# Prologue of a one-core adaLN block placed anew: inputs in parts, modulation in two parts, new orders on four engines

**Profile.** One profiled execution on the slowest core, in us unless ns is written; L12 is line 12 of the kernel. 1 busy time (PEld: TensorE's weight loads), 2 busy tenths in 40 slices (PEclk: granted clock), 3 DMA queues, 4 the chain that ended last, 5 costly groups with the idle time before them and its releaser, 6 DMA issues.

```text
span 722.0 us, 11698 instructions
## 1 busy us (share of the span) xinstructions
PE 672.1 (93%) x4133; PEld 596.4 (83%) x4133; DVE 564.9 (78%) x1110; ACT 458.9 (64%) x746; POOL 453.9 (63%) x515
## 2 busy tenths in 40 slices
PE   5885787999999999999999999999999999899995
PEld 4674665998998989898898989898998988798884
DVE  3755668978788878978888878978798866988974
ACT  1443726586776768585866768675967767556662
POOL 2036456567668777577667778677766775757552
PEclk9998868999999999999999999999999999999998
DMA  5340001001020200211020201111010101010000
GB/s 207 135 153 15 23 0 67 0 23 52 1 95 8 61 8 8 88 24 52 0 96 9 66 1 38 59 23 52 0 38 11 42 1 37 1 38 1 37 30 30
DMA packets 13146, 29.45 MB, mean 41 GB/s; under 512 B 1344, under 2 KB 8592, under 8 KB 12064
## 3 DMA queue, kind: packets, MB, share of 16 engines
q1 hardware_dynamic: 12944, 28.64, 11.8%
q10 hardware_dynamic: 144, 0.06, 0.0%
HBM read 20.25 MB, written 8.45 MB: 40 GB/s over the span
## 4 chain that ended last, share of the span: by engine, by line
PE 51%; DVE 25%; ACT 12%; issue 6%; POOL 4%; DMA 2%; DVEq 0%; SPq 0%; POOLq 0%; ACTq 0%
PE U L1033 5%; PE U L1031 5%; PE U L1032 5%; PE Y L1031 5%; PE Y L1032 4%; PE Y L1033 4%; PE Q L1033 3%; PE Q L1031 3%; PE Q L1032 3%; DVE a_lo L893 3%; ACT er L533 3%; DVE xn_b L866 3%; DVE wk L880 3%; DVE zv L904 2%; DVE hT_lo L787 2%
## 5 line engine op out<-in xcount | busy, mean ns | idle before, releaser
L429 POOL TENSOR_SCALAR wk<-wk,cst 128x512 f32<-128x512 f32 x128 | 92.8, 726 | 150.6 <-DVE wk L887 149.9
L1031 PE MATMUL Y<-w_hi,a_hi 128*128 128x256 f32 x512 | 147.3, 288 | 3.5 <-DVE a_lo L893 3.4
L1033 PE MATMUL Y<-w_hi,a_lo 128*128 128x256 f32 x512 | 144.8, 283 | 0.0
L1032 PE MATMUL Y<-w_lo,a_hi 128*128 128x256 f32 x512 | 144.6, 282 | 0.0
L578 ACT ACTIVATE nt<-U,cst 128x512 int32<-128x512 f32 x128 | 87.6, 685 | 67.2 <-PE U L1033 67.2
L584 ACT ACTIVATE wk<-wk,cst 128x512 f32<-128x512 f32 x128 | 92.5, 723 | 49.3 <-DVE wk L880 49.2
L887 DVE SCALAR_TENSOR_TENSOR wk<-wk,gcoef,U 128x512 f32<-128x512 f32 x128 | 94.3, 736 | 32.9 <-ACT wk L584 32.6
L893 DVE SCALAR_TENSOR_TENSOR a_lo<-wk,a_hi 128x512 fp32r<-128x512 f32 x128 | 109.1, 852 | 7.3 <-ACT a_hi L592 7.3
L1031 PE MATMUL U<-h_hi,w_hi 128*128 128x512 f32 x256 | 108.6, 424 | 4.5 <-DVE wk L887 2.9
L880 DVE SCALAR_TENSOR_TENSOR wk<-U,nt 128x512 f32<-128x512 f32 x128 | 87.1, 680 | 31.6 <-ACT nt L578 31.5
L1031 PEld LDWEIGHTS Y<-w_hi,a_hi 128*128 128x128 f32 x512 | 96.7, 189 | 9.9 <-DVE a_lo L893 6.0
(11 more groups left out here) (163 smaller groups left out, 1545.2 us busy)
## 6 DMA issues: line engine op xcount, KB each, us to landing
xr<-in_L_attn_x SPq DMA_DIRECT2D x8, 1024.0 KB, 4.8
out<-xr SPq DMA_DIRECT2D x16, 512.0 KB, 2.6
xr<-in_L_ffn_W SPq DMA_DIRECT2D x2, 1024.0 KB, 6.8
qk_b<-full_rows SPq DMA_DIRECT2D x7, 256.0 KB, 3.6
q_ring<-in_L_wmod SPq DMA_DIRECT2D x1, 1536.0 KB, 6.3
ga_b<-full_rows SPq DMA_DIRECT2D x8, 128.0 KB, 2.7
bv_b<-full_rows SPq DMA_DIRECT2D x8, 128.0 KB, 3.0
go_b<-full_rows SPq DMA_DIRECT2D x8, 128.0 KB, 3.6
```

What stands on the lines that cost most here:

```text
L429: gp.tensor_scalar(wk[:, f % 4, :], wk[:, f % 4, :], 1.0, cst[:, c // FC // GPB, FC + f:FC + f + 1], ALU.mult, ALU.add).then_inc(tb_s, 1)
L1031: pe.matmul(out, a[0], b[0], start=first, stop=False)
L1032: pe.matmul(out, a[0], b[1], start=False, stop=False)
L1033: return pe.matmul(out, a[1], b[0], start=False, stop=last)
```

**Starting point.**

| | before |
|---|---|
| median of 3 runs | 724.99 us (723.72 to 725.04) |
| profiled execution, its own time | 723.75 us |
| its span in the trace | 722.0 us |
| TensorE busy | 672.1 us (93%) |
| VectorE busy | 564.9 us (78%) |
| ScalarE busy | 458.9 us (64%) |
| GpSimd busy | 453.9 us (63%) |
| chain of work that ended last | TensorE 51%, VectorE 25%, ScalarE 12%, issue 6%, GpSimd 4%, DMA 2% |

**Reference program.**

```python
# x (8,1024,256), c (8,256), wmod (256,1536), 16 heads of 16, d_ff 1024
mod = (silu(c) @ wmod).reshape(8, 6, 1, 256)
sa, ca, ga, sb, cb, gb = (mod[:, i] for i in range(6))
ga = (2*(ga >= 0) - 1) * maximum(abs(ga), 0.25)      # gb the same
h = layernorm(x) * (1 + ca) + sa
q, k, v = elu(h@Wq + bq) + 1, elu(h@Wk + bk) + 1, h@Wv + bv    # by head
kv, k_sum = sum_n k v^T, sum_n k
att = ((q @ kv) / (q . k_sum + 1e-6)) @ Wo + bo
x = x + ga * att
h = layernorm(x) * (1 + cb) + sb
hid = h @ W1 + b1
act = relu(hid + (cos(th)*w_re + sin(th)*w_im) * w_im * sin(th + 0.1*hid) * 0.1)
out = x + gb * (act @ W2 + b2)
```

**Change tried.** x of batch row 0 is loaded in two halves, the first ahead of everything but c; the columns of the modulation matrix are loaded as 0 to 511 (shift and scale of the attention) and 512 to 1535, into other parts of the same ring; the modulation is computed in two parts. x of batch row 1 is loaded ahead of W1. On GpSimd `rstd_a(2)` stands ahead of the features of group 0, `rstd_a(3)` and the first two `pre_add` ahead of the features of group 1, and the last two `pre_add` ahead of `rstd_b(0)`. VectorE, ScalarE and TensorE get written-out orders in place of the loop over H. A few waits are added where the new order needs them. The windows are not touched. On GpSimd the helper functions only move up in the text. Cut diff:

```diff
 # sync: loads
-            sp.dma_start(wm, wmod.rearrange("(k p) n -> p k n", p=P)).then_inc(ld_wm, 16)
-            sp.dma_start(xr[:, 0, :, :], x_v[0]).then_inc(x_in, 16)
+            sp.dma_start(xr[:, 0, 0:TPG, :], x_v[0, :, 0:TPG, :]).then_inc(x_half, 16)
+            sp.dma_start(wm_a, wmod_v[:, :, 0:2 * D]).then_inc(ld_wm, 16)
             for i, w in enumerate((Wq, Wk, Wv)):
...
+            sp.dma_start(xr[:, 0, TPG:ROWS, :], x_v[0, :, TPG:ROWS, :]).then_inc(x_in, 16)
+            sp.dma_start(wm_b, wmod_v[:, :, 2 * D:6 * D]).then_inc(ld_wb, 16)
...
+            sp.wait_ge(x_in, 16)
+            sp.dma_start(xr[:, 1, :, :], x_v[1]).then_inc(x_in, 16)
             sp.wait_ge(wqkv_hi_s, 1)
             sp.wait_ge(wqkv_lo_s, 1)
             sp.wait_ge(bias_mm, 2)
             sp.dma_start(stage_w1, W1.rearrange("(k p) n -> p k n", p=P)).then_inc(ld_w1, 16)
-            sp.wait_ge(x_in, 16)
-            sp.dma_start(xr[:, 1, :, :], x_v[1]).then_inc(x_in, 16)
 # gpsimd
             rstd_a(0)
             rstd_a(1)
+            rstd_a(2)
             feature_k(0)
             feature_q(0, 0, 0)
-            rstd_a(2)
+            pre_add(0, 0, 0)
+            rstd_a(3)
+            pre_add(1, 0, 1)
             feature_k(1)
             feature_q(1, 0, 1)
-            rstd_a(3)
-            pre_add(0, 0, 0)
-            pre_add(1, 0, 1)
+            feature_q(2, 1, 0)
             feature_k(2)
-            feature_q(2, 1, 0)
             q_times_ksum(1, 0, 1)
+            pre_add(2, 1, 0)
+            pre_add(3, 1, 1)
             rstd_b(0)
             q_scale(1, 0, 1)
-            pre_add(2, 1, 0)
-            pre_add(3, 1, 1)
             post_add(0, 0, 0)
 # scalar: the loop over H becomes
+            negative_part(0, 0)
+            hT_high(1, 0, 1, U, h_early[1])
+            copy_v(0, 0)
+            hT_high(1, 1, 1, U, h_early[1])
+            negative_part(0, 1)
+            negative_part(0, 2)
+            negative_part(0, 3)
+            exps(0, 0)
+            copy_v(0, 1)
+            exps(0, 1)
+            hT_high(2, 0, 0, U, h_early[0])
+            act.wait_ge(ld_w1, 16)
+            act.activation(w1_hi[:, :, :], stage_w1, ACT.Copy).then_inc(w1_hi_s, 1)
...
+            copy_qT(0, 1, U)
+            act.wait_ge(ld_w2, 16)
+            act.activation(w2_hi[:, :, :], stage_w2, ACT.Copy).then_inc(w2_hi_s, 1)
             h2_high(0, 0, 0, U)
+            negative_part(3, 0)
 # vector
+            modulation(0, Q[1][:, 0:2 * DC * BATCH])
+            theta_in_turns()
             stats_a(1, 0, 1)
-            theta_in_turns()
+            hT_low(0, 0, 0, U, h_early[0])
+            hT_low(0, 1, 0, U, h_early[0])
+            apply_a(1, 0, 1)
+            qkv_bias()
             dve.wait_ge(wqkv_hi_s, 1)
             dve.tensor_tensor(wqkv_lo[:, :, :], stage_qkv, ...)
+            modulation(1, Y[1][:, 0:2 * DC * BATCH])
+            gates()
+            add_qk_row(0, 0, 0)
+            stats_a(2, 1, 0)
+            add_qk_row(0, 1, 0)
+            apply_a(2, 1, 0)
+            add_qk_row(0, 2, 0)
+            add_qk_row(0, 3, 0)
+            hT_low(1, 0, 1, U, h_early[1])
+            hT_low(1, 1, 1, U, h_early[1])
+            stats_a(3, 1, 1)
+            hT_low(2, 0, 0, U, h_early[0])
+            add_qk_row(1, 0, 0)
...
+            add_qk_row(1, 3, 0)
+            hT_low(2, 1, 0, U, h_early[0])
+            apply_a(3, 1, 1)
+            add_qk_row(2, 0, 1)
+            read_kv(0)
+            add_qk_row(2, 1, 1)
+            add_qk_row(2, 2, 1)
+            dve.wait_ge(w1_hi_s, 1)
+            dve.tensor_tensor(w1_lo[:, :, :], stage_w1, ...)
...
+            sine_factors()
+            add_qk_row(3, 0, 1)
+            apply_b(0, 0, 0)
+            add_qk_row(3, 1, 1)
+            normaliser(1)
             h2_low(0, 0, 0, U)
-            h2_low(0, 1, 0, U)
             dve.wait_ge(w2_hi_s, 1)
             dve.tensor_tensor(w2_lo[:, :, :], stage_w2, ...)
-            sine_factors()
+            add_qk_row(3, 2, 1)
+            h2_low(0, 1, 0, U)
 # tensor: after the biases of q, k and v, the gates (columns 2*D and 5*D), row 0 and the second part
+            modulate(Y[1], wm_b, (D, 2 * D))
+            pe.wait_ge(wqkv_lo_s, 1)
+            project(0, 0, h_early[0])
+            transpose_a(1, U)
+            project(0, 1, h_early[0])
+            project(0, 2, h_early[0])
+            project(0, 3, h_early[0])
+            pe.wait_ge(modT_s, 2)
+            pe.wait_ge(ld_w1, 16)
+            pe.wait_ge(row0_s, 1)
...
+            transpose_a(2, U)
+            project(1, 0, h_early[1])
+            project(1, 1, h_early[1])
+            sum_kv(0, 0)
+            sum_kv(0, 1)
+            project(1, 2, h_early[1])
+            project(1, 3, h_early[1])
+            project(2, 0, h_early[0])
+            project(2, 1, h_early[0])
+            sum_kv(1, 0)
+            sum_kv(1, 1)
+            transpose_a(3, U)
+            project(2, 2, h_early[0])
+            turn_kv(0)
+            project(2, 3, h_early[0])
+            m_products(0)
+            transpose_q(0, U)
+            attention_out(0, 0, 0, Y)
+            attention_out(0, 1, 0, Y)
+            project(3, 0, h_early[1])
+            project(3, 1, h_early[1])
+            sum_kv(2, 0)
             pe.wait_ge(qT_s, 2)
             transpose_h(0, U)
+            sum_kv(2, 1)
+            project(3, 2, h_early[1])
+            project(3, 3, h_early[1])
```

More of the change, by code:

```diff
@@ L137, in adaln_block @@
         Q = [pb("Q0"), pb("Q1")]
[L140 to L141 removed]
+        wm_a = q_ring[:, 0, TPG:ROWS, :].rearrange("p t d -> p (t d)").rearrange("p (k n) -> p k n", k=DC)
+        wm_b = q_ring[:, 1, :, :].rearrange("p t d -> p (t d)").rearrange("p (k n) -> p k n", k=DC)
         xn_rows = xn_b[0:BATCH, :, :].rearrange("p t d -> p (t d)")
@@ L160, in sem @@
             return ctx.enter_context(nc.semaphore(name))
+        x_half, ld_wb, th_turned, th_rd, gate_mm = (
+            sem(n) for n in ("x_half", "ld_wb", "th_turned", "th_rd", "gate_mm"))
         ld_c, ld_wm, ld_qkv, ld_rows, ld_th, ld_wo, ld_w1, ld_w2 = (
@@ L392, in feature_q @@
                     gp.wait_ge(exp_s, TPG * H + 2 * pair + 2)
+                    if H == GPB:
+                        gp.wait_ge(gate_mm, 1)
+                        gp.wait_ge(mod_mm, 2)
                     gp.tensor_tensor(place, zq[:, t, 0:D], er[:, t, 0:D], ALU.add).then_inc(q_s, 1)
@@ L438, in residual @@
                     gp.tensor_tensor(place, zv[:, t, :], place, ALU.add).then_inc(y_out, 1)
+            make(gp.memset(ident[:, :], 0.0))
+            make(gp.affine_select(out=ident[:, :], in_=ident[:, :], compare_op=ALU.not_equal, fill=1.0,
+                                  base=0, pattern=[[-1, P]], channel_multiplier=1))
+            make(gp.memset(ones[:, :], 1.0))
+            make(gp.memset(expo[:, :], -0.5))
+            make(gp.memset(mask[:, :], 1.0))
+            heads = mask[:, :].rearrange("p (j e) -> p j e", e=HD)
+            make(gp.affine_select(out=heads, in_=heads, compare_op=ALU.is_ge, fill=0.0, base=0,
+                                  pattern=[[-HD, P // HD], [0, HD]], channel_multiplier=1))
+            make(gp.affine_select(out=heads, in_=heads, compare_op=ALU.is_ge, fill=0.0, base=HD - 1,
+                                  pattern=[[HD, P // HD], [0, HD]], channel_multiplier=-1))
+            assert made[0] == CONSTS
             rstd_a(0)
             rstd_a(1)
+            rstd_a(2)
             feature_k(0)
             feature_q(0, 0, 0)
-            rstd_a(2)
+            pre_add(0, 0, 0)
+            rstd_a(3)
+            pre_add(1, 0, 1)
             feature_k(1)
             feature_q(1, 0, 1)
-            rstd_a(3)
-            pre_add(0, 0, 0)
-            pre_add(1, 0, 1)
+            feature_q(2, 1, 0)
             feature_k(2)
-            feature_q(2, 1, 0)
             q_times_ksum(1, 0, 1)
+            pre_add(2, 1, 0)
+            pre_add(3, 1, 1)
             rstd_b(0)
             q_scale(1, 0, 1)
-            pre_add(2, 1, 0)
-            pre_add(3, 1, 1)
             post_add(0, 0, 0)
@@ L497, in _ @@
         def _(act):
[L499 to L511, removed]
             def hT_high(H, ch, g, banks=Q, h=hT):
@@ L517, in hT_high @@
                     act.wait_ge(v_mm, 2 * H)
+                elif 2 <= H < AHEAD:
+                    act.wait_ge(v_mm, 2 * H - 2)
                 if H == 0:
-                    act.wait_ge(cst_s, 2)
+                    act.wait_ge(cst_s, 1)
                 act.activation(h[0][:, ch, :], banks[ch][:, :], ACT.Identity,
@@ L567, in h2_high @@
                     act.wait_ge(v_mm, 2 * AHEAD)
+                else:
+                    act.wait_ge(cst_s, 2)
+                    act.wait_ge(v_mm, 2 * AHEAD - 2)
                 act.activation(h2_hi[:, g, ch, :], banks[ch][:, :], ACT.Identity,
@@ L592, in act_high @@
                 act.activation(a_hi[:, f % 2, :], wk[:, f % 4, :], ACT.Relu).then_inc(ahi_s, 1)
```

(164 more changed lines are left out.)

45 lines of the change are left out of this document (1 added, 44 removed).

**Forecast.** A chain through VectorE, ScalarE and GpSimd was taken to bound the prologue, with TensorE waiting. Waits of 17.4 us, loads 3 and clock 3, less 4 of costs, gave about 19 us: 724.99 - 19 = 706 us, between 696 and 717.

**Outcome.** The kernel now needs 2.3% less time.

The changed kernel takes 707.65 us (median of 4 runs, 706.16 to 708.3) against 724.36 us for the kernel before, timed beside it: 16.7 us less, ratio 0.9773 (95% interval 0.975 to 0.9796). The profiled execution took 708.3 us with a span of 706.5 us (before: 722.0 us). TensorE is busy for 666.9 us of it (94%; before 672.1), VectorE for 558.3, ScalarE for 459.3 and GpSimd for 455.3 us.

What follows compares the result with a forecast made beforehand.

Steps and rivals of the forecast that it cites:

- The 1/std of group 3: Prologue, VectorE: normalised rows of group 3 lose their 7.89 us wait and 3.8 us of a step beside GpSimd's `pre_add`.
- The 1/std of group 2: Prologue, VectorE: normalised rows of group 2 no longer wait 5.72 us for a 1/std that GpSimd makes after the features.
- The adds of the attention's bias: GpSimd, prologue: two `pre_add` ahead of group 1's features cost 5 us, partly hidden; 4 us together with the half projection.
- a displaced half projection: Half of group 3's projection comes behind the transposes of group 0's feed-forward input; within the 4 us cost.
- The earlier loads: Front of the prologue: earlier x and the smaller first modulation start the projections some 3 us sooner.
- The slow clock: TensorE in the prologue: being fuller, it should return some 3 us of the slow clock.
- The way in which it could have turned out slower: GpSimd's group 0 `pre_add` awaits DRAM rows, delaying group 3's 1/std and group 1's features; 729 us, slower at 0.09.

**Why the prediction was right, and which of its terms were not.**

The prediction said 706 us, 19 us less than before; measured are 707.65 us, 16.7 us less. The direction, the place (the prologue) and the mechanism (waits that GpSimd's order made) were right. Several terms of the sum were not, and that it still came within 2 us is luck: 5.7 us of gain that hardly came, and 2.8 us too much on another term, stand against a cost of 4 us a part of which turned out as a gain of 4.9 us.

**The main cause.** GpSimd runs its instructions in the one order that the program gives it, and that order decided when the 1/std of later groups were ready. Put alone into the kernel before, the new order of GpSimd gave 714.07 against 723.53 us, 9.5 of the 16.7 us. Taken back in parts from the changed kernel, the 1/std of group 3 (with two of the adds of the attention's bias to x) costs 8.9 us (716.54 us) and the last two of those adds cost 4.9 us (712.53 us): 13.8 of the 16.7 us if the two add up (no kernel took both back at once). Alone the new order of GpSimd gives less; the trace shows one reason. In VectorE's old order the statistics of group 2 come late, so that GpSimd's features of group 0, now behind the 1/std made from them, start 3.9 us later than before. What the new orders of the other engines and the loads would give with GpSimd's old order was not measured.

**The 1/std of group 3, said to be worth 7.89 us of waiting and 3.8 us of a long step: right.** In the changed kernel VectorE waits for nothing there and takes 1.38 instead of 5.15 us, and putting that part back brings a wait of 8.53 us and the 5.15 us again. At the end it is worth 8.9 us (with the two adds that moved along), not 11.7.

**The 1/std of group 2, said to be worth 5.72 us: the step that failed.** The wait fell to 0.83 us and hardly anything came of it: the features of groups 0 and 1 start 17.55 us apart before, and 18.00 us apart after (16.4 us in two other traces of that order). The prediction took the wait to be on the path because everything behind it stood still, and did not ask which engine would come next. It was TensorE, busy for 37.27 of the 38 us from 20 to 58 us (before 32.85). That is shown by the kernel in which 32 small products (4 us), made for the bias of the feed-forward part, are taken out of that stretch and put into TensorE's idle time: the distance falls to 13.0 us and the time to 702.41 us. So the wait for 1/std had turned into a wait for TensorE, and a further 5.2 us could be had. The same products stood at the same place before the change (from 35.03 us, for 3.81 us); what moving them would have given there was not tried.

**The adds of the attention's bias, entered as a cost of 4 us together with a displaced half projection: wrong in sign for the adds.** The first two show no cost, since GpSimd still sits idle for 6.40 us ahead of the features of group 1. What the half projection costs no run shows. The last two gain 4.9 us where they are now, in time that GpSimd spent waiting for the second normalisation; before, they stood behind it and beside the last steps of VectorE, three of which took 1.2 us instead of 0.17 us for 128x8 values.

**The earlier loads, said to be worth 3 us: right at the front, not shown at the end.** The first projection starts at 22.70 instead of 25.66 us, and with the loads in the old order at 25.81 us. But that kernel takes 708.67 us, 1.0 us more than the changed one, with overlapping intervals; the full stretch of TensorE that follows in any case may hide part of it. How much of the end is the loads' stays open, between nothing and the 3 us forecast.

**The slow clock, said to give back 3 us: open.** Over the prologue the granted clock of TensorE is 0.87 before (115 us) and 0.88 after (100 us). By these figures an estimate of what was missing to full clock is 15 us before (0.13 of 115) and 12 us after (0.12 of 100), which is the forecast size; but how much of it lay on the path no run shows. The reason given, a fuller TensorE, holds only in part: it is busy for 78% of that time instead of 72%, but the hole in its work only moved, from 60-70 us to 70-80 us, where the clock is 0.54, and the attention products behind it take 5.97 us instead of 6.72.

**What the prediction had not entered.** The scaling of q on VectorE takes 5.63 instead of 2.90 us, and it now runs wholly beside GpSimd's adds of group 2, where before it did so only in part. What that costs at the end no run shows. The Trainium skill, "SBUF — State Buffer", section "Who interferes with whom", says that VectorE's second port pair is shared with GpSimd under an exclusive lock, and that a VectorE step in a two-port mode, or one with two inputs in SBUF beside a GpSimd instruction that reads SBUF, contends for it. The traces agree as to the price: the normalised rows take 1.38 us alone and 5.15 to 5.22 us beside GpSimd's adds, in all four places where they stood wholly beside them; in which mode they ran no trace shows.

**The way in which it could have turned out slower** (the first add waits for a row that goes through DRAM, and holds back all behind it) did not happen: that row's load was issued at 31.35 us and the add ran at 41.64 us directly behind the features.

**What to carry to other kernels.**

On an engine that runs in order, ask of each short instruction that others wait for what long work stands ahead of it, and of each long one that nobody awaits whether it can go into a gap; moving two 1/std and eight adds on one engine was worth 9.5 us here by itself. Before a removed wait is entered as a gain, look up how busy the other engines are in that stretch: here one that went to 98% (37.27 of 38 us) held the same instructions back, until work that wasn't urgent left that stretch too. Prices of steps on VectorE depend on what GpSimd does beside them, so a new order must be priced with its neighbours.

**What the runs showed of the hardware.**

The smallest steps suffered most beside GpSimd: a VectorE step of 128x8 values with two inputs went from 0.17 to 1.2 us, about the time of one of GpSimd's adds of 128x512 (1.25 us), a factor of seven; the normalised rows went up by a factor of 3.7, to 1.29 us for each of their four steps, and the scaling of q by 1.9 from a place that was already partly beside such adds. The neighbour matters as well: in the kernel before, rows of the second normalisation, of the same shape, took 2.20 us instead of 1.38 beside GpSimd's scaling of q (2.51 us).

TensorE's granted clock was not only low behind idle time. It also fell behind runs of small products (128x8 each). Behind 32 of them in the changed kernel eight transposes took 1.95 us and the matmuls with 512 columns 0.63 us each by the records, against 1.06 and 0.39 us in the kernel without those products ahead of them (in the four other traces that have the transposes behind those products, they took 1.38 to 1.76 us).
